# A paced second fill, a first pass begun inside the second route, and projections placed ahead of the last chunk's statistics

### What does this kernel compute?

```python
def ffn(x, expert_sel, keys, values):          # xf: 4096 x 128
    sel = sigmoid(xf @ expert_sel.T)           # 4096 x 64
    sel_val, sel_idx = top_k(sel, 4)
    gates = zeros(4096, 64) with sel_val put at sel_idx
    h = einsum('nd,kde->nke', xf, keys)        # expert size 128
    return einsum('nke,kev->nv', relu(h) * gates[:, :, None], values)

def attn(x, Wq, bq, Wk, bk, Wv, bv):           # causal, D = 128, S = 1024
    Q, K, V = x @ Wq.T + bq, x @ Wk.T + bk, x @ Wv.T + bv
    return softmax(causal(Q @ K.T / sqrt(128))) @ V

x = x + 0.5 * ffn(layernorm(x), ...)
x = x + attn(layernorm(x), ...)
x = x + 0.5 * ffn(layernorm(x), ...)
```

### What was edited?

The zero fill of the second half's table is 8 transfers of 1 MB. Before, all were queued at once behind the first part of the experts, with the second part behind them. Now six of them are issued one by one, each when four more copies of the first route are out (`x_out` at 4, 8, ... 24); the second part of the experts and the last two fills follow the loads of the first four groups, and the third and fourth parts follow the loads of the next two groups. TensorE and VectorE begin the first pass (its steps -2 and -1) inside the second route; ScalarE's order there is as it was. In the last four steps of the second pass VectorE takes the statistics of the first attention's chunks 0, 1 and 2 and normalises them (ScalarE did that before), and in both attentions chunks 0 to 2 are turned and projected before the statistics of the fourth are waited for.

```diff
--- before.py
+++ after.py
@@ -64,7 +64,8 @@
     BUILT = 4
     LAST = ROUTES - 1
     PARTS = 4
-    AHEAD = 1
+    FILL_STEP = 2
+    FILL_AMONG = 6
     EP = E // PARTS
     UNROLLED = [5 * UN, UN, 5 * UN, UN]
     PLACED_BEFORE = [2, 0, 4, 6]
@@ -412,20 +413,21 @@
                 load_x(c)
             sp.wait_ge(zero_ready, 1)
             rows = P * zero.shape[1] // D
-            for h in range(HALVES):
-
-                for k in range(SLOTS[h] // rows):
-                    sp.dma_start(Xs[h][k * rows:(k + 1) * rows, :].rearrange("(p a) d -> p (a d)", p=P),
-                                 zero[:, :]).then_inc(filled[h], 16)
-                    if h == 0 and k == 1:
-                        load_weights()
-                if h == 0:
-                    for c in range(RC, NT // CH):
-                        load_x(c)
-                    load_experts(sp, 0)
-                else:
-                    for i in range(AHEAD, HALVES):
-                        load_experts(sp, i)
+
+            def fill(h, k):
+                sp.dma_start(Xs[h][k * rows:(k + 1) * rows, :].rearrange("(p a) d -> p (a d)", p=P),
+                             zero[:, :]).then_inc(filled[h], 16)
+
+            for k in range(SLOTS[0] // rows):
+                fill(0, k)
+                if k == 1:
+                    load_weights()
+            for c in range(RC, NT // CH):
+                load_x(c)
+            load_experts(sp, 0)
+            for k in range(FILL_AMONG):
+                sp.wait_ge(x_out, 2 * (FILL_STEP * k + 2))
+                fill(1, k)
 
             def scatter_done(r):
 
@@ -462,14 +464,17 @@
                     for g in range(UN):
                         load(g, n0 + g, g % UN)
                 if r == 0:
-                    load_experts(sp, HALVES)
+                    load_experts(sp, 1)
+                    for k in range(FILL_AMONG, SLOTS[1] // rows):
+                        fill(1, k)
                 if r >= HALVES:
 
                     sp.wait_ge(combined, HT * (r - HALVES + 1))
                 for g in range(UN, UN + 2):
                     load(g, n0 + g, g % UN)
                 if r == 0:
-                    load_experts(sp, HALVES + 1)
+                    for i in range(HALVES, PARTS):
+                        load_experts(sp, i)
                 turns = (ng - UN - 2) // UN
                 with sp.Fori(0, turns) as i:
                     for u in range(UN):
@@ -656,6 +661,8 @@
                 for j in range(2):
                     nc.tensor.matmul(bank45[:, j, :], ones_b[:, :], runs[:, j * eh:(j + 1) * eh, :].rearrange("p e t -> p (e t)"),
                                      start=False, stop=False)
+                if r == 1:
+                    experts(0, rest=False)
                 pe.wait_ge(start_ready, r)
                 nc.tensor.matmul(bank67[0:1, 1, 0:NG * SG], ones_b[0:E, 0:1], past[:, 0:NG * SG],
                                  start=True, stop=True).then_inc(owner_mm, 1)
@@ -912,11 +919,16 @@
                                                 wT[:, 2, :], start=True, stop=True)
                     last.then_inc(chunk_mm, 1)
 
-                for c in range(2 * BC + 1):
-                    if c < 2 * BC:
-                        turn_chunk(base + c, bank01[:, c % 2, :], pair * HT + c * CH)
-                    if c >= 1:
-                        project(c - 1)
+                def turn(c):
+                    turn_chunk(base + c, bank01[:, c % 2, :], pair * HT + c * CH)
+
+                turn(0)
+                for c in range(1, 2 * BC - 1):
+                    turn(c)
+                    project(c - 1)
+                project(2 * BC - 2)
+                turn(2 * BC - 1)
+                project(2 * BC - 1)
 
                 score_bank = (bank45, bank67)
 
@@ -985,7 +997,7 @@
 
             route_blocks()
             route(1)
-            experts(0)
+            experts(0, begin=False)
             experts(1)
             attend(0)
             route(2)
@@ -1027,25 +1039,6 @@
                 if idx >= 2:
                     act.wait_ge(chunk_mm, idx - 1)
                 nc.scalar.copy(nT[:, c, :], place).then_inc(nT_ready, 1)
-
-            def norm_steps(base, chunks, tile0, after=None, once=None, ahead=False):
...
 
             def route_part(r, c, part):
 
@@ -1169,10 +1162,9 @@
                         gates_out(g - (NG - UNROLLED[r]) - 16)
                     if r == LAST and g in (0, 1):
                         gates_out(BUILT // 2 + g)
-                    if r == 1 and g == NG - 2:
-                        inverse_spread(ATT_BASE[0], 0)
-                        act.wait_ge(x_mm, 2 * HT)
-                        normalise(ATT_BASE[0], 0, 0)
+                    if r == 1 and g is not None and 0 <= g - (NG - UNROLLED[r]) < 2 * BC - 1:
+                        c = g - (NG - UNROLLED[r])
+                        inverse_spread(ATT_BASE[0] + c, c % 2)
 
                 skewed(act, r, step, begin, rest)
 
@@ -1192,24 +1184,33 @@
                                          bias=bk_c[:, 0:1]).then_inc(k_ready, 1)
 
                 base = ATT_BASE[pair]
+                spread_of = lambda c: inverse_spread(base + c, c % 2)
+                rows_of = lambda c: normalise(base + c, c % 2, HT + c * CH)
+                turned_of = lambda c: copy_turned(base + c, c % 2, bank01[:, c % 2, :])
+                final = 2 * BC - 1
                 if pair == 0:
-
-                    norm_steps(base, 2 * BC, 0, lambda c: project_out(c - 1) if c else None, ahead=True)
+                    for c in range(final):
+                        turned_of(c)
+                        if c:
+                            project_out(c - 1)
+                    project_out(final - 1)
+                    spread_of(final)
+                    turned_of(final)
                 else:
                     act.wait_ge(scattered[1], 16 * TOP * HT)
-                    spread_of = lambda c: inverse_spread(base + c, c % 2)
-                    rows_of = lambda c: normalise(base + c, c % 2, HT + c * CH)
-                    turned_of = lambda c: copy_turned(base + c, c % 2, bank01[:, c % 2, :])
-
-                    for c in range(2 * BC + 2):
+                    for c in range(final + 2):
                         if c >= 2:
                             turned_of(c - 2)
                         if c >= 3:
                             project_out(c - 3)
-                        if 1 <= c <= 2 * BC:
+                        if 1 <= c <= final:
                             rows_of(c - 1)
-                        if c < 2 * BC:
+                        if c < final:
                             spread_of(c)
+                    spread_of(final)
+                    rows_of(final)
+                    project_out(final - 1)
+                    turned_of(final)
                 project_out(2 * BC - 1)
 
                 def exps(j):
@@ -1329,6 +1330,25 @@
             def attend_spread(pair, c):
                 dve.wait_ge(combined, pair * HT + (c + 1) * CH)
                 spread(ATT_BASE[pair] + c, c % 2, pair * HT + c * CH)
+
+            def normalise_first(c):
+                shifts(ATT_BASE[0] + c, c % 2)
+                dve.wait_ge(shift_ready, ATT_BASE[0] + c + 1)
+                for q in range(CH):
+                    last = nc.vector.tensor_scalar(xln[:, c * CH + q, :], res[:, c * CH + q, :],
+                                                   rstd[:, c % 2, q:q + 1], shift[:, c % 2, q:q + 1], ALU.mult, ALU.add)
+                last.then_inc(normed, 1)
+
+            def begin_attend(k):
+                if k < 2:
+                    attend_spread(0, k)
+                elif k == 2:
+                    dve.wait_ge(x_mm, 2 * HT)
+                    normalise_first(0)
+                    attend_spread(0, 2)
+                elif k == 3:
+                    normalise_first(1)
+                    normalise_first(2)
 
             def slots_of(h, ts, tiles=NG * SG):
 
@@ -1389,6 +1409,8 @@
                 nc.vector.tensor_scalar(start_d[:, :], ident[0:E, 0:E], start_c[:, 0:1], None, ALU.mult).then_inc(start_ready, 1)
                 if r == HALVES:
                     shifts(ATT_BASE[1], 0)
+                elif r == 1:
+                    experts(0, rest=False)
 
                 dve.wait_ge(owner_mm, r)
                 nc.vector.tensor_scalar(owner[0:1, h, 0:NG * SG], bank67[0:1, 1, 0:NG * SG], float(E - 1), None, ALU.min).then_inc(owner_ready, 1)
@@ -1759,9 +1781,9 @@
                     assert me.count - n_before == per_turn
                     me.count += per_turn * (turns - 1)
                 for g in range(NGR[r] - UNROLLED[r], NGR[r]):
+                    if r == 1:
+                        begin_attend(g - (NGR[r] - UNROLLED[r]))
                     step(g, N0[r] + g, g)
-                    if r == 1 and g == NG - 2:
-                        attend_spread(0, 0)
 
             def attend(pair, between):
```

(16 more changed lines are left out.)

### Where does the old version spend its time?

The page is one execution under the profiler, slowest core; times in us unless marked ns, Lnnn a source line. Parts: engine busy times, 40 slices in busy tenths (PEclk is TensorE's granted clock), DMA queues, the critical chain, the costliest instruction groups (busy, mean ns, idle before and its releaser), DMA issues.

```text
span 663.7 us, 15657 instructions
## 1 busy us (share of the span) xinstructions
PE 568.6 (86%) x4257; PEld 509.4 (77%) x4258; DVE 387.1 (58%) x1843; ACT 364.5 (55%) x744; POOL 425.2 (64%) x462
## 2 busy tenths in 40 slices
PE   2699857999989998479885599978999999999797
PEld 2599837999989998256663367667998989999696
DVE  7777472338723644556668845676457453655672
ACT  5275314766767766555562556554755557776400
POOL 3066457777337777777763777774777735777772
PEclk9999659999999999698995899977989999999989
DMA  8999869988779886222211111116977657999794
GB/s 318 394 405 356 301 215 357 282 278 261 234 242 288 280 263 215 66 54 52 53 48 29 45 52 53 52 53 192 286 238 227 209 174 232 283 280 268 200 346 182
DMA packets 86715, 138.67 MB, mean 209 GB/s; under 512 B 12289, under 2 KB 48129, under 8 KB 83457
## 3 DMA queue, kind: packets, MB, share of 16 engines
q1 hardware_dynamic: 70320, 98.85, 44.8%
q0 software_dynamic: 15616, 38.04, 18.5%
q10 hardware_dynamic: 720, 1.08, 0.4%
HBM read 65.31 MB, written 72.61 MB: 208 GB/s over the span
## 4 chain that ended last, share of the span: by engine, by line
PE 57%; POOL 12%; DVE 10%; issue 9%; DMA 6%; ACT 4%; DVEq 0%; ACTq 0%; SPq 0%; POOLq 0%
PE bank L793 14%; PE bank L804 13%; POOL yg L576 12%; PE bank L780 7%; PE bank L881 4%; PE bank L935 3%; PE bank L958 3%; PE bank L748 3%; DMA sorted_in<-yg,work 2%; DMA sorted_out<-yout 2%; DVE res L1679 2%; PE bank L948 2%; PE bank L627 2%; DVE stats L1293 1%; PE bank L615 1%
## 5 line engine op out<-in xcount | busy, mean ns | idle before, releaser
L576 POOL DMA_INDIRECT yg<-sorted_out,pos x192 | 183.1, 954 | 92.1 <-issue 92.1
L559 POOL DMA_INDIRECT sorted_in<-xln,pos x192 | 188.8, 984 | 80.0 <-issue 57.3
L1704 DVE COPY wk<-keys_sb 128x128 f32 x528 | 91.2, 253 | 112.9 <-PE bank L793 96.8
L793 PE MATMUL bank<-sxT,wk 128*128 128x128 f32 x1056 | 144.5, 281 | 8.0 <-ACT sxT L1150 3.9
L804 PE MATMUL bank<-vals_sb,hT 128*128 x1056 | 141.4, 278 | 0.0
L793 PEld LDWEIGHTS bank<-sxT,wk 128*128 128x128 f32 x1056 | 131.7, 196 | 11.5 <-issue 6.2
L804 PEld LDWEIGHTS bank<-vals_sb,hT 128*128 128x128 f32 x1056 | 130.2, 194 | 0.6
L1164 ACT COPY yout<-bank 128x512 f32<-128x512 f32 x132 | 77.4, 586 | 55.6 <-PE bank L804 35.5
L1156 ACT ACTIVATE hT<-bank 128x512 f32<-128x512 f32 x132 | 79.0, 599 | 40.1 <-PE bank L793 39.2
L1150 ACT COPY sxT<-bank 128x512 f32<-128x512 f32 x132 | 77.8, 590 | 34.9 <-PE bank L780 33.3
L780 PE MATMUL bank<-ident,xin 128*128 128x128 f32 x528 | 83.0, 282 | 8.5 <-DMA xin<-sorted_in 6.6
(11 more groups left out here) (220 smaller groups left out, 749.4 us busy)
## 6 DMA issues: line engine op xcount, KB each, us to landing
xin<-sorted_in SPq DMA_DIRECT2D x132, 256.0 KB
sorted_out<-yout SPq DMA_DIRECT2D x128, 256.0 KB
sorted_in<-work SPq DMA_DIRECT2D x17, 1024.0 KB, 14.7
keys_sb<-in_L_ffn_keys_dram SPq DMA_DIRECT2D x4, 1024.0 KB, 13.4
vals_sb<-in_L_ffn_values_dram SPq DMA_DIRECT2D x4, 1024.0 KB, 13.5
sorted_in<-xln,pos POOLq DMA_INDIRECT x192, 2.2
yg<-sorted_out,pos POOLq DMA_INDIRECT x192
res<-in_L_attn_x_dram SPq DMA_DIRECT2D x8, 256.0 KB, 9.1
```

The source lines that it names most:

```text
L559: nc.gpsimd.indirect_dma_start(out=Xs[h], out_offset=bass.IndirectOffsetOnAxis(ap=pos[:, t, k:k + 1], axis=0), in_=xln[:, t, :], in_offset ...
L576: nc.gpsimd.indirect_dma_start(out=yg[:, m % YR, k, :], out_offset=None, in_=Ys[h], in_offset=bass.IndirectOffsetOnAxis(ap=pos[:, h * HT + ...
L793: last = nc.tensor.matmul(bank23[:, s, q * P:(q + 1) * P], wk[:, u, q, :], sxT[:, s, q * P:(q + 1) * P], start=True, stop=True)
L1704: last = nc.vector.tensor_copy(wk[:, s, q, :], keys_sb[:, bass.ds(e, 1), :].rearrange("p o d -> p (o d)"))
```

### How fast was the old version?

| | us |
|---|---|
| median of 3 runs | 669.1 |
| lowest, highest | 663.93, 670.5 |
| the profiled execution, its own time | 665.45 |
| its span | 663.7 |

### Did it help?

The kernel now needs 1.0% more time.

| | before, us | after, us | ratio, 95% interval |
|---|---|---|---|
| median | 669.38 (663.93 to 670.5) | 675.97 (674.44 to 677.41) | 1.0104 [1.0064, 1.0145] |
| the profiled execution, its own time | 665.45 | 677.41 | |
| its span | 663.7 | 675.5 | |

The medians here are of four runs of each kernel. The change made the kernel slower by about 1%, 6.6 us between the medians. The two profiled executions lie 12 us apart, so a row of one trace beside one of the other shows where the time went better than how much it is.

What follows compares the result with a forecast made beforehand. The prediction took the kernel as bound by its transfers up to about 111 us. From 669.1 us it took 8 for the first pass and 2 for the second attention, giving 659 us, between 650 and 667.

Steps and rivals of the forecast that it cites:

- The first route stands still for 16.0 us: First route: a scatter waits behind queued fills; pacing them takes out most of 16.0 us, copies ending 10 to 12 sooner.
- Beginning the first pass inside the second route: Start of the first pass: beginning it early, inside the second route, hides two or three us more.
- The bytes do not vanish: First pass: 4 MB now stand before its first stores, and the stall there lasts until those bytes are through.
- the gap: The stretch between 80 and 90 us, where the DMA engines are slack, at a share of 0.37.
- The rule of the first half: Up to about 111 us the kernel is bound by its transfers, and the bytes do not vanish.
- the term drawn from it: First pass: at most 6.3 us of idle DMA time to win, plus a little both sides; its end 8 us earlier.
- The row of gathers on GpSimd moves as a whole: From 192.5 to 315.6 us: gathers start when the first pass is stored, so its 8 us gain lies on the path.
- the first attention's new order: First attention: the new order gives almost nothing, since its later steps wait for the gathers on GpSimd.
- The second attention gives 2 us: Second attention: third chunk's projection, 2.6 us, leaves the wait behind the fourth's statistics; a scatter may take part; 2 us counted.
- The way in which the time could end on the other side: First pass: 4 MB double the 9.4 us stall, outweighing the earlier start; about 677 us; slower by over 1%: chance 0.09.
- the late second scatter: Second scatter: it now waits for the last fill and is delayed by the 4 MB; part of the 677 us case.
- the gain of the first step: First route: its copies end some 10 to 12 us sooner, as pacing takes out most of the 16.0 us.

### Why was the prediction wrong?

The main cause of the loss is SyncE's new order of transfers, which takes 4 MB (two zero fills and the second part of the experts) out of the first route and issues them in the first pass. With six fills, each held for four more copies, the 16 DMA engines were idle for 16.5 us of the 50 us between 40 and 90 us, against 7.0 before (shares of 0.67 and 0.86), and the 4 MB not moved there had to be moved between 90 and 120 us, where the share was 0.95 before and is 1.02 now. The first pass, which shares those engines, came out of its stall at 118.6 us instead of 111.3, and everything behind moved with it. With SyncE's order alone put back the kernel took 666.8 us, 0.9966 [0.9933, 0.9999] of the time before; with that order alone changed it took 674.7 us, 1.0085 [1.0049, 1.0122]; with half of the 4 MB left in the route it took 670.8 us. Holding fills for copies is not the loss by itself: with all eight fills and the second part held that way, but inside the route, the kernel took 666.6 us.

Step by step, with each step of the prediction in a few words:

1. *The first route stands still for 16.0 us, so that its copies end 10 to 12 us sooner with paced fills.* This failed. The last copy starts at 81.2 us, where it was 82.9. A line "DMA" in the chain runs from the issue of a transfer to its landing, and the engines may work meanwhile. In the kernel before they did. TensorE was busy for 37.5 of the 40 us from 40 to 80 us before (the second half of them at a mean granted clock of 0.80), and for 39.1 after, so that little could be won. The two halves of that stretch, before and then after (engines' busy us with TensorE's first, then PEclk, DMA share, GB/s):

```profile
40.00:60.00 20.00, 19.31 (x161) 18.10 (x159) 16.00 (x74) 14.11 (x37) 13.54 (x15) 1.00 1.01 383
60.00:80.00 20.00, 18.18 (x122) 17.26 (x122) 11.77 (x55) 7.82 (x20) 9.51 (x10) 0.80 0.96 327
```

```profile
40.00:60.00 20.00, 19.57 (x154) 18.79 (x153) 13.34 (x62) 13.68 (x36) 12.37 (x13) 0.91 0.80 286
60.00:80.00 20.00, 19.49 (x146) 18.13 (x145) 13.52 (x65) 9.98 (x25) 11.37 (x12) 0.91 0.69 246
```

   The waits of 40 to 90 us before (who waited for what: us in total, times, longest):

```profile
ACT yg L1141 <- DMA sorted_in<-yg,work: 10.5, 5, 3.8
...
DVE work L1521 <- PE bank L731: 5.4, 1, 5.4
```

   ScalarE's copies waited 10.5 us for scatters, in five pieces, and VectorE stood 5.4 us in one. In the rest of that time TensorE multiplied on and VectorE chose experts for the second route, with five scatter buffers between. Once the scatters were quick, that work was the path. In the waits of the same stretch after, no wait for a transfer is left among the large ones; the copies and VectorE wait for TensorE instead:

```profile
ACT yg L1134 <- PE bank L755: 11.1, 10, 3.7
DVE work L1537 <- PE bank L746: 8.3, 5, 3.3
```

   The chain after goes by turns through TensorE and VectorE's selection, which it passes three times at 4.9 to 5.1 us each (46.72 to 51.77, 57.80 to 62.66 and 67.03 to 71.92). In the other traces with SyncE's new order the gain was not much larger: with that order alone the last copy started at 78.6 us, 4.3 sooner. And the end of the route is not what decides: with SyncE's order put back the last two copies started only at 83.4 us, and that kernel was the faster one by 7.9 us (666.8 and 674.7).

2. *Beginning the first pass inside the second route hides two or three us.* It brought little and took as much. The first group's second product starts 1.7 us sooner (100.02 to 98.37), but TensorE, in program order, waits for the first loads inside the route, so that VectorE's step that finds each tile's expert (`owner`) stands 6.8 us and the slots are ready some 6 us later. With the begin alone taken back out of the change the kernel took 674.5 us, 1.0093 [1.005, 1.0136] against 1.0104 with it: no difference that can be measured.

3. *The bytes do not vanish, so that the most that can be won is the idle DMA time of the gap, 6.3 us, and the first pass ends 8 us earlier.* The rule of the first half was right and is what decided; the term drawn from it had the wrong sign. The prediction assumed that a route which ends sooner fills the gap. It does not: after the sixth fill, at 69.49 us, SyncE issues nothing until the first load at 87.55, and the share between 80 and 90 us is 0.34 (0.37 before). With SyncE's new order alone, where the last copy started 4.3 us sooner, it was 0.42. The pacing opened more idle time ahead of the gap (0.80 and 0.69 in 40 to 60 and 60 to 80 us, where it had been 1.01 and 0.96). The gathers that follow the first pass start 8.7 us later instead of 8 earlier.

   GpSimd's scatters of the first route took 10.6 us to land (median) with SyncE's fills queued all at once, and 3.9 us with the fills paced. That agrees with the Trainium skill, page "DMA: Bandwidth & Descriptors", section "Issuing engines are not separate DMA queues", which says that transfers issued by different engines run on the same 16 DMA engines and interleave. A load of the first pass that SyncE issued behind the third and fourth parts landed after 14.62 us, where the first load, with nothing of SyncE's issued in the 17 us ahead of it, needed 2.73. That agrees with the section "Queues, rings and completion order" of the same page of the Trainium skill, which says that each DMA engine consumes one issuer's descriptors in ring order. But that order was not the main cause: with the same transfers issued so that loads and stores of the first groups went ahead of those parts, the kernel still took 674.2 us, 1.0066 [1.0035, 1.0097].

4. *The row of gathers on GpSimd moves as a whole, and the first attention's new order gives almost nothing.* The first held: the row starts 8.7 us later and ends 9.4 us later. Nothing in these rows speaks against the second; the new order of the first attention was not run alone.

5. *The second attention gives 2 us.* The traces fit that where it acts: its last addition to V moves from 386.44 to 393.63, 7.2 us, while the end of the gathers before it had moved by 9.4, so 2.2 us were won between. It was then lost again, as the prediction had named in part. GpSimd's scatter for the third pass starts with the first slots, ahead of the place where the 2.2 us are won, and moved from 366.2 to 375.6; SyncE's loads wait for its end (12.5 us before, 15.0 after) and are issued from 459.14 us on (449.27 before). The chain of the kernel after has there

```profile
458.36 0.96 PE bank L671 x2
459.32 2.74 issue
462.06 1.94 PE bank L787 x8
```

   and in the kernel before the third pass followed without such a gap, at 451.99. The pass begins 10.1 us later (451.99 to 462.06): nothing is left of the 2.2.

The way in which the time could end on the other side was named with its mechanism, a stall lengthened by 4 MB, and its time, 677 us; the median came out at 676.0. That the two figures lie so close is in part luck: the stall was to double and outweigh an earlier start, but the long transfer grew from 9.43 to 14.62 us and there was hardly an earlier start; and the late second scatter, which it named beside the stall, was not the cause. This way was weighed far too low, because the gain of the first step was taken from one line of the chain, without the waits and the busy time of the same stretch.

Between the third pass and the end another 1.7 us are added in these two executions (10.1 to 11.8 us). The last gather on the chain ends 9.4 us later (626.51 to 635.88). What adds to that is the transfer of rows behind it, which lands after 5.93 us where it was 4.10, and the products behind that, which take 27.34 us where they took 26.71.

One thing stays open. With SyncE's order put back, what is left of the change took 666.8 us; the ratio of 0.9966 with an interval that ends at 0.9999 hardly parts it from the kernel before, and no row here shows where that gain would lie.

### What carries over to other kernels?

Before a transfer is held back in favour of others, add up the bytes that have to be moved until the next point that needs them all, and look at the idle share of the DMA engines in that stretch: where they are busy throughout, a paced transfer is only moved later, and the time in which pacing leaves them idle has to be paid back there (here 9.5 us more idle time, and the next row of gathers 8.7 us later). A long "DMA" line in a chain of waits is a latency, not a loss; the list of waits of the same stretch tells how long an engine really stood for it, and the busy time of the others tells what would take its place as the path (here a line of 16.0 us, with TensorE busy for 37.5 of 40 us around it).

### What did the runs show of the hardware?

SyncE itself was held while it issued. The experts are issued in transfers of 1 MB, and most of them took 0.43 to 0.51 us to issue in the first pass, but the first of the third part took 8.01 us, with 5.5 MB issued in the 6.5 us ahead of it (4.20 us in the kernel before, with 3.5 MB in 5.8 us); the loads behind it in SyncE's program were issued only after it. The timeline of SyncE, before and after (start, length, engine, line, operation):

```profile
95.08 4.20 SPq L375 DMA_DIRECT2D keys_sb<-in_L_ffn_keys_dram  x1
99.32 0.46 SPq L376 DMA_DIRECT2D vals_sb<-in_L_ffn_values_dram  x1
```

```profile
94.08 8.01 SPq L376 DMA_DIRECT2D keys_sb<-in_L_ffn_keys_dram  x1
102.13 0.45 SPq L377 DMA_DIRECT2D vals_sb<-in_L_ffn_values_dram  x1
```

What limits how much may be outstanding was not tried.
